# Query, key and value projections from high and low float32r parts in three products

### What is the reference?

```python
def attention(x, ctx, adj, mask):
    Q = heads(layernorm(x), Wq, bq)      # float32, [4, 512, 256] @ [256, 256]
    K = heads(ctx, Wk, bk)
    V = heads(ctx, Wv, bv)
    scores = Q @ K.T / 4 + adj           # 16 heads of 16 features
    scores = where(mask == 0, -inf, scores)
    return x + softmax(scores) @ V @ Wo.T + bo

x = attention(x, ctx, adj, mask)
return x + experts(layernorm(x))         # top-k routing, 16 experts, shared expert
```

### Which lines change?

The weights of q, k and v, the normed x and the context are kept as a high part (rounded to float32r) and a low part (the rest), and each product becomes three float32r products by the helper `exact`, which stood in the kernel already for the experts. ScalarE makes the high parts of the weights, of the first context and of xT; VectorE the low parts of the q and k weights and of xT; GpSimd the low part of the v weights, all low parts of the context, and the high parts of the later contexts. To make room there are 16 buffers of turned weights in place of 20 (the raw weights of q, k and v land in three of them) and two sets of q and k stacks in place of three, with the loads of the stacks moved to a later step.

```diff
@@ -36,9 +36,9 @@
 STORES = (len(Q_PART), 3)
 
 BATCH_STEPS = 64
-QK_RING = 3
+QK_RING = 2
 SP_RING = 13
-PT_SETS = 5
+PT_SETS = 4
 LAG = 7
 PV_AT, PV_EVERY = 5, 4
 BY_VECTOR = (1, 3, 6, 8, 12, 14)
@@ -50,7 +50,7 @@
 BY_TENSOR = 2
 
 
-START = [(-15, "xT", 0, "act", 4), (-15, "xT", 1, "act", 5), (-13, "k", 0, "act", 3), (-11, "q", 0, "act", 6),
+START = [(-15, "xT", 0, "dve", 4), (-15, "xT", 1, "dve", 5), (-13, "k", 0, "act", 3), (-11, "q", 0, "act", 6),
          (-10, "sk", 0, "act", 3), (-9, "sk", 1, "act", 4), (-8, "q", 1, "dve", 0), (-7, "sq", 0, "act", 5),
          (-6, "sq", 1, "act", 6)]
 START_LATER = [(4, "k", 1, "dve"), (6, "v", 0, "dve"), (8, "v", 1, "dve"), (11, "v", 2, "dve"), (14, "v", 3, "dve")]
@@ -83,7 +83,7 @@
             jobs += [Job(step, kind, 0, i, engine, False) for step, kind, i, engine in START_LATER]
         else:
             steps = (FIRST_PROJECTIONS if b == 1 else PROJECTIONS[:4]) + PROJECTIONS[4:]
-            kinds = [("xT", 0, "act"), ("xT", 1, "act"), ("q", 0, "dve"), ("k", 0, "dve"), ("q", 1, "dve"),
+            kinds = [("xT", 0, "dve"), ("xT", 1, "dve"), ("q", 0, "dve"), ("k", 0, "dve"), ("q", 1, "dve"),
                      ("k", 1, "dve"), ("v", 0, "dve"), ("v", 1, "dve"), ("v", 2, "dve"), ("v", 3, "dve")]
             for step, (kind, i, engine) in zip(steps, kinds):
                 jobs.append(Job(at + step, kind, b, i, engine, False))
@@ -197,9 +197,11 @@
 
         am0 = sb("am0", [P, QT, S], F32, att)
         va0 = sb("va0", [P, QT, H, 32], F32, att)
-        wq, wk, wv = [sb(f"w_{n}", [P, DC, D], F32, att) for n in "qkv"]
+        in_high = [sb(f"w_{n}_hi", [P, DC, D], F32R, att) for n in "qkv"]
+        in_low = [sb(f"w_{n}_lo", [P, DC, D], F32R, att) for n in "qkv"]
         ctx_sb = sb("ctx_sb", [P, DC, S], F32, att)
-        xlnT = sb("xlnT", [P, DC, S], F32, att)
+        ctx_hi, ctx_lo = [sb(f"ctx_{n}", [P, DC, S], F32R, att) for n in ("hi", "lo")]
+        xlnT_hi, xlnT_lo = [sb(f"xlnT_{n}", [P, DC, S], F32R, att) for n in ("hi", "lo")]
         q32 = [sb(f"q32_{i}", [P, S], F32, att) for i in range(2)]
         parts = [sb(f"parts{i}", [P, 3, S], BF16, att) for i in range(2)]
         mk = [sb(f"mk{i}", [P, S], F32, att) for i in range(2)]
@@ -213,6 +215,7 @@
         sp = [sb(f"sp{i}", [P, S], F32, att) for i in range(SP_RING)]
         mn = sb("mn", [P, SP_RING], F32, att)
         pt = [sb(f"pt{i}", [P, S], F32, att) for i in range(4 * PT_SETS)]
+        in_raw = [pt[12 + i][:, :].rearrange("p (c f) -> p c f", c=DC) for i in range(3)]
 
         att.close()
 
@@ -399,6 +402,11 @@
         s_x0 = [sem(f"first_x_in{i}") for i in range(2)]
         s_xn0 = sem("first_tiles_normed")
         s_cin = sem("ctx_in")
+        s_chi = sem("first_ctx_high")
+        s_clo = sem("ctx_low")
+        s_whigh = sem("input_weights_high")
+        s_wlow = [sem(f"w_{n}_low") for n in "qkv"]
+        s_xhi = sem("xT_high")
         s_mask = [sem(f"mask_in{i}") for i in range(2)]
         s_adj = sem("adj_in")
         s_adj0 = [sem(f"first_adj_in{i}") for i in range(3)]
@@ -517,7 +525,7 @@
 
             def load_ctx(b):
                 if b:
-                    wait_job(sp, "v", b - 1, 3)
+                    sp.wait_ge(s_clo, DC * b)
                 sp.dma_start(ctx_sb[:, :, :], ctxT.rearrange("(c p) t -> p c t", p=P)[:, :, S * b:S * b + S]).then_inc(s_cin, 16)
 
             def load_adj(b):
@@ -558,18 +566,18 @@
 
             for i in range(2):
                 sp.dma_start(x1[:, 2 * i:2 * i + 2, :], x_v[:, 2 * i:2 * i + 2, :]).then_inc(s_x0[i], 16)
-            sp.dma_start(wk[:, :, :], WkT.rearrange("(c p) f -> p c f", p=P)).then_inc(s_wk, 16)
+            sp.dma_start(in_raw[1], WkT.rearrange("(c p) f -> p c f", p=P)).then_inc(s_wk, 16)
             load_ctx(0)
             for i, src in enumerate((bq, bk)):
                 sp.dma_start(bqk[:, i, :], src.rearrange("(c p) -> p c", p=P), allow_slow_non_contiguous=True).then_inc(s_bqk, 16)
-            sp.dma_start(wq[:, :, :], WqT.rearrange("(c p) f -> p c f", p=P)).then_inc(s_w, 16)
+            sp.dma_start(in_raw[0], WqT.rearrange("(c p) f -> p c f", p=P)).then_inc(s_w, 16)
             for qt in range(2):
                 load_first_adj(qt)
                 load_mask(0, qt)
             load_first_adj(2)
             for qt in range(2, QT):
                 load_mask(0, qt)
-            sp.dma_start(wv[:, :, :], WvT.rearrange("(c p) f -> p c f", p=P)).then_inc(s_wv, 16)
+            sp.dma_start(in_raw[2], WvT.rearrange("(c p) f -> p c f", p=P)).then_inc(s_wv, 16)
             sp.dma_start(bv_b[:, :], bv.rearrange("(a f) -> a f", a=1).to_broadcast([P, D])).then_inc(s_wv, 16)
             load_x(1)
             for s in range(FIRST, LAST):
@@ -587,7 +595,6 @@
                     load_adj(1)
                     for k in range(2, 4):
                         store_parts(0, k)
-                    load_qk(2)
                     load_ctx(1)
                     sp.dma_start(bo_b[:, :], bo.rearrange("(a f) -> a f", a=1).to_broadcast([P, D])).then_inc(s_ws, 16)
                     sp.dma_start(wo[:, :, :], WoT.rearrange("(c p) f -> p c f", p=P)).then_inc(s_ws, 16)
@@ -606,8 +613,8 @@
                         load_mask(b, (2, 3, 26, 31).index(r))
                     if r in store_at:
                         store_parts(b, store_at.index(r))
-                if (s + 28) % 16 == 0 and QK_RING <= (s + 28) // 16 < 4 * B:
-                    load_qk((s + 28) // 16)
+                if (s + 15) % 16 == 0 and QK_RING <= (s + 15) // 16 < 4 * B:
+                    load_qk((s + 15) // 16)
                 b = s // BATCH_STEPS - 1
                 if b >= 0 and s % BATCH_STEPS == (31 if b == B - 1 else 44):
                     sp.wait_ge(s_xn, norm_n[2, b])
@@ -695,6 +702,21 @@
                 link(pool.tensor_copy(p[:, 1, :], q[:, :]))
                 pool.tensor_tensor(p[:, 2, :], q[:, :], p[:, 1, :], ALU.subtract).then_inc(s_parts, 1)
 
+            def ctx_low(b, c):
+
+                if b:
+                    pool.wait_ge(s_cin, 16 * (b + 1))
+                    wait_job(pool, "v", b - 1, 3)
+                    link(pool.tensor_copy(ctx_hi[:, c, :], ctx_sb[:, c, :]))
+                else:
+                    pool.wait_ge(s_chi, c + 1)
+                pool.tensor_tensor(ctx_lo[:, c, :], ctx_sb[:, c, :], ctx_hi[:, c, :].bitcast(F32), ALU.subtract).then_inc(s_clo, 1)
+
+            def value_weight_low():
+
+                pool.wait_ge(s_whigh, 3)
+                pool.tensor_tensor(in_low[2][:, :, :], in_raw[2], in_high[2][:, :, :].bitcast(F32), ALU.subtract).then_inc(s_wlow[2], 1)
+
             def build_am(b, qt):
 
                 m, signal, count = mask_place(b, qt)
@@ -765,14 +787,21 @@
                                                 base=-E * m, pattern=[[-1, P]], channel_multiplier=1))
                     link(pool.affine_select(out=earlier[:, :], in_=same_e[:, :], compare_op=ALU.is_gt, fill=0.0,
                                             base=0, pattern=[[1, P]], channel_multiplier=-1))
+                if s == -12:
+                    for c in range(DC):
+                        ctx_low(0, c)
                 if s == -1:
                     for qt in range(2):
                         build_am(0, qt)
                     for k in range(2, 4):
                         split(0, k)
+                if s == 0:
+                    value_weight_low()
                 if s == 20:
                     add_bias(0)
                 if 0 < b < B:
+                    if r in ((18, 19) if b == 1 else (4, 6)):
+                        ctx_low(b, (18, 19).index(r) if b == 1 else (4, 6).index(r))
                     if r in split_at:
                         split(b, split_at.index(r))
                     if r in (24, 28, 46, 50):
@@ -832,10 +861,6 @@
             def empty(j):
                 act.wait_ge(s_m, j.n + 1)
                 m = bank(j)
-                if j.kind == "xT":
-                    if j.b:
-                        wait_job(act, "k", j.b - 1, 1)
-                    i = act.activation(xlnT[:, j.i, :], m[:, :], ACT.Copy)
                 if j.kind in ("sk", "sq"):
                     i = act.activation((qs, ks)[j.kind == "sk"][0][:, j.i, :], m[0:6 * DH, :], ACT.Copy)
                 if j.kind == "aT":
@@ -852,6 +877,18 @@
                     i = act.activation(q32[n][:, :], m[:, :], ACT.Identity, bias=bias, scale=scale)
                 i.then_inc(s_done["act"], 1)
 
+            def xT_high(j):
+
+                act.wait_ge(s_m, j.n + 1)
+                if j.b:
+                    wait_job(act, "k", j.b - 1, 1)
+                act.activation(xlnT_hi[:, j.i, :], bank(j)[:, :], ACT.Copy).then_inc(s_xhi, 1)
+
+            def input_weight_high(i, signal, count):
+
+                act.wait_ge(signal, count)
+                act.activation(in_high[i][:, :, :], in_raw[i], ACT.Copy).then_inc(s_whigh, 1)
+
             def high_part(e, k, j):
 
```

(40 more changed lines are left out.)

### What does the profiler show before the change?

The page is one execution under the profiler, slowest core; times in us unless marked ns, Lnnn a source line. Parts: engine busy times, 40 slices in busy tenths (PEclk is TensorE's granted clock), DMA queues, the critical chain, the costliest instruction groups (busy, mean ns, idle before and its releaser), DMA issues.

```text
span 739.6 us, 14847 instructions
## 1 busy us (share of the span) xinstructions
PE 704.5 (95%) x5234; PEld 565.4 (76%) x5234; DVE 600.8 (81%) x1432; ACT 491.2 (66%) x828; POOL 241.9 (33%) x235
## 2 busy tenths in 40 slices
PE   7789999999999999998899998999999999999994
PEld 5455665656665666665677788999999999999994
DVE  4888998899789898985789729888888888888752
ACT  3688898878887898893421126666666666666641
POOL 7429607270445500024101211333333333333322
PEclk9999999999999999999999999999999999999997
DMA  7683555242452314000600147777777767777522
GB/s 259 193 227 107 150 157 133 76 132 55 138 147 65 76 41 129 30 1 1 199 30 1 44 167 221 208 204 204 205 204 207 202 200 199 199 200 204 166 43 28
DMA packets 78380, 100.80 MB, mean 136 GB/s; under 512 B 5744, under 2 KB 55280, under 8 KB 78320
## 3 DMA queue, kind: packets, MB, share of 16 engines
q1 hardware_dynamic: 72176, 91.65, 41.6%
q0 software_dynamic: 6144, 8.39, 6.5%
HBM read 82.20 MB, written 17.83 MB: 135 GB/s over the span
## 4 chain that ended last, share of the span: by engine, by line
PE 73%; DVE 12%; ACT 6%; issue 5%; POOL 1%; DMA 1%; SPq 1%; DVEq 0%; POOLq 0%; ACTq 0%
PE ps_t L1352 8%; PE ps_t L1442 7%; PE ps_t L1444 7%; PE ps_t L1443 7%; PE ps_u L1363 6%; PE ps_s L1335 5%; PE ps_s L1557 4%; PE ps_s L1556 4%; PE ps_s L1558 4%; ACT sp L823 3%; PE ps_m L1352 3%; PE ps_u L1444 2%; PE ps_u L1442 2%; PE ps_u L1443 2%; DVE sp L997 2%
## 5 line engine op out<-in xcount | busy, mean ns | idle before, releaser
L823 ACT ACTIVATE sp<-sp,mn 128x512 f32<-128x512 f32 x256 | 181.5, 723 | 40.1 <-DVE mn L997 39.3
L997 DVE CUSTOM_DVE_ANT_0 sp<-ps_s,am 128x512 f32<-128x512 f32 x256 | 172.0, 685 | 26.8 <-PE ps_s L1335 26.0
L1352 PEld LDWEIGHTS ps_t<-ident,sp 128*128 128x128 f32 x776 | 91.9, 141 | 54.6 <-issue 20.7
L1352 PE MATMUL ps_t<-ident,sp 128*128 128x128 f32 x776 | 117.8, 276 | 2.9 <-DVE pt L1005 1.1
L1442 PE MATMUL ps_t<-x_hi,w_hi 128*128 128x256 f32 x384 | 111.4, 290 | 0.8 <-DVE x L1105 0.5
L1444 PE MATMUL ps_t<-x_hi,w_lo 128*128 128x256 f32 x384 | 108.9, 284 | 0.0
L1443 PE MATMUL ps_t<-x_lo,w_hi 128*128 128x256 f32 x384 | 108.9, 284 | 0.0
L794 POOL DMA_INDIRECT xg<-xn_rows,idx x32 | 40.4, 1262 | 208.0 <-DVE wt L1265 203.1
L1335 PE MATMUL ps_s<-ks,qs 96*128 96x512 bf16 x256 | 97.4, 382 | 3.7 <-DMA ks<-k_parts 1.9
L963 ACT ACTIVATE gl<-ps_t 128x256 f32<-128x256 f32 x96 | 36.9, 384 | 78.1 <-PE ps_t L1444 77.1
L368 DVE TENSOR_TENSOR w_lo<-raw,w_hi 128x1024 fp32r<-128x1024 f32 x64 | 77.9, 1218 | 0.0
(11 more groups left out here) (260 smaller groups left out, 1545.9 us busy)
## 6 DMA issues: line engine op xcount, KB each, us to landing
raw<-in_WgT SPq DMA_DIRECT2D x32, 512.0 KB, 3.8
raw<-in_WuT SPq DMA_DIRECT2D x32, 512.0 KB, 3.8
wd<-in_WdT SPq DMA_DIRECT2D x32, 512.0 KB, 4.3
q_stacks<-parts SPq DMA_DIRECT2D x48, 128.0 KB
qs<-q_stacks SPq DMA_DIRECT2D x15, 384.0 KB, 4.5
mk<-in_mask SPq DMA_DIRECT2D x14, 256.0 KB, 5.8
k_parts<-parts SPq DMA_DIRECT2D x24, 128.0 KB
am<-in_adj SPq DMA_DIRECT2D x3, 1024.0 KB, 7.5
```

The source lines that it names most:

```text
L823: act.activation(sp[u % SP_RING][:, :], sp[u % SP_RING][:, :], ACT.Exp, bias=mn[:, u % SP_RING:u % SP_RING + 1], scale=-1.0).then_inc(s_ex ...
L997: dve.tensor_tensor_reduce(sp[u % SP_RING][:, :], ps_s[u % 3][:, :], am[b % 2][:, qt, :], 1.0, LARGEST, ALU.add, ALU.min, mn[:, u % SP_RIN ...
L1352: i = pe.transpose(turn_bank[s][:, P * qt:P * qt + P], sp[(4 * h + qt) % SP_RING][:, P * kt:P * kt + P], ident[:, :])
```

### How fast was the old version?

| what | value |
| --- | --- |
| time, median of 3 runs | 742.64 us |
| profiled execution, its own time and its span | 741.64 us, 739.6 us |
| TensorE busy, over the span | 704.5 us (95%) |
| VectorE busy | 600.8 us (81%) |
| ScalarE busy | 491.2 us (66%) |
| GpSimd busy | 241.9 us (33%) |
| chain that ended last, by engine | PE 73%, DVE 12%, ACT 6%, issue 5% |
| adding the mask (L997, 128x512), mean of 256 | 685 ns |

### What was expected?

TensorE was taken to set the pace from about 50 us to attention's end. A gain of 6.5 us against a 6.0 us start wait and 0.7 us of subtractions gave +0.2 us: 742.8 us, 8 in 10 between 739.0 and 747.0.

### What happened to the run time?

Change in run time: +1.1%.

The changed kernel takes 750.54 us (median of 4 runs, 747.81 to 751.64) against 741.9 us in the same comparison: a ratio of 1.0112, 95% interval 1.0073 to 1.0151. The forecast was 742.8 us, from 739.0 to 747.0.

A forecast was written before the change was run, and what follows sets the result against it.

The forecast's parts named there:

- A wait of about 6 us for the v weights: At the start: TensorE waits for GpSimd's low part of the v weights behind the splits; score 8 some 6 us late.
- The beginning before the first score should hardly move: Kernel start up to score 0: claimed to hardly move, with no term in the sum.
- Products that save 7.6 us of TensorE: Attention, batches 1 to 3: 24 q or k chunks and 12 v jobs, 0.21 us less each, 7.6 us removed.
- The price of 0.108 us for 256 columns: Product cost from the expert stage, 556 matmuls in 60.00 us; put a q or k chunk at about 0.65 us.
- 6.5 us of gain that reach the end: Attention from about 50 us: of 7.6 us taken from TensorE, 6.5 us booked as gain.
- The deduction for VectorE's six subtractions: Attention: VectorE gets six more subtractions of about 0.7 us, so 6.5 us of the 7.6 are booked.
- Shorter rings without a wait: Shorter rings of buffers and stacks bring no wait, as pieces are freed before the step that refills them.
- 0.7 were forecast: After score 8, up to 50 us: two new subtractions on the nearly full VectorE cost up to 0.7 us more.
- The slower case that the prediction named: VectorE, at 87%, swallows half of TensorE's gain while the 6 us stay: about 747 us; slower by over 0.3% had 0.30.

### Why was the prediction wrong?

The main cause of the loss: the changed kernel prepares its first batch later, on the chain that everything behind it waits for, and the largest piece is GpSimd's order of work. It makes the low part of the v weights (36.22 to 37.5 us) behind its two splits, in which it cuts q and k of the first batch into three bf16 parts, and TensorE waits 7.57 us for it. With that one operation put ahead of the splits the kernel took 745.22 us in place of 750.54 (742.4 before the change). With that and GpSimd's low parts of the first context put behind the norming of x it took 742.76 us, which can't be told from the kernel before. All of the loss is at the start: the first product with V came 11.5 us later (57.73 us against 46.23), and in all variants with the three products attention then ran from there to its end in 289.3 to 289.5 us, against 292.15 before. "Score 0" and "score 8" below are the scores of attention's steps 0 and 8.

- **A wait of about 6 us for the v weights: right.** Argued from the splits' place in the kernel before, it came where it was forecast. From score 0 to score 8 the changed kernel took 16.32 us and the kernel before 9.31, so 7.0 us more. Not all of it would go with the wait: with the wait removed score 8 came 5.67 us earlier and then waited 2.78 us for the transfer of the stacks, itself late by the start's delay.
- **"The beginning before the first score should hardly move": wrong, the step that failed first.** It was put at nothing, with no reason given, and score 0 came 3.57 us late; as the splits hang on the same chain, everything behind it came late too. The products of k began 2.59 us later (12.80 against 10.21) and their emptying 3.62 later (15.75 against 12.13); from there to score 0 nothing more was lost. In the first of these steps two engines met. While GpSimd subtracted the context's parts (8.60 to 11.14 us), VectorE's four norming operations took 3.77 us, against 1.39 before; apart they took 1.39 again. The Trainium skill has the rule, in "SBUF — State Buffer", section "SBUF: two separate sides": VectorE and GpSimd share a pair of SBUF ports as an exclusive lock; of two instructions that need it the one that starts first holds it to its end, and the other is blocked. The traces agree where GpSimd subtracts: with batch 0 left in float32 three VectorE operations on 128x4 took 1.23, 1.19 and 1.18 us beside GpSimd's subtractions of 1.27, 1.26 and 1.26, and 0.16 each in the kernel before. They do not show it beside GpSimd's conversion of a mask: VectorE's low part of the q weights took 0.68 us there, and 1.79 beside the subtractions. Putting the two engines' work apart gave score 0 only 0.35 us, since k then waited for the context's low part; with batch 0 left in float32 score 0 was at 20.05 us, as before. The 3.57 us are thus the price of making parts at all before the first score, and the meeting of the two engines is only one form of it.
- **TensorE's clock was taken as given: wrong.** The granted clock was 1.00 in the first 50 us before the change, and 0.83 (0 to 20 us) and 0.77 (20 to 50 us) after. TensorE had stood still for 2.80 us before the first turns of x, and its next products, to 16 us, ran at the lower of its two levels (1.2 GHz): 0.43 us from one 512-column product to the next, and 0.23 at the upper (2.4 GHz). Six products of k took 2.7 us (12.80 to 15.51) in place of about 6 x 0.23 = 1.4 (an estimate). That the standing still brought the lower level is not shown: with both of GpSimd's operations moved TensorE stood for 1.94 us at that place and the clock from 10 to 20 us was 0.97, and in another run with the same start it stood for 1.61 us and the clock was 0.66. Nor was the clock's share of the loss isolated in a run of its own.
- **Products that save 7.6 us of TensorE: too much.** The price of 0.108 us for 256 columns was a mean over a stretch of the expert stage; where the products stand in attention, one follows the other after 0.118 (256 columns) or 0.23 us (512 columns). From score to score a chunk of q or k (half of a job's products) saves 0.16 us and a v job 0.14, where 0.21 was forecast for each: 24 x 0.16 + 12 x 0.14 = 5.5 us.
- **6.5 us of gain that reach the end: wrong, 2.9 were measured.** TensorE's busy share (59.90 of 60.00 us) was read as "TensorE alone sets the pace". Of the 5.5 us saved about half arrived. With 16.7 us taken from TensorE in batches 1 to 3 (one product in place of three) attention became 9.1 us shorter, 55%, and TensorE's waits for PSUM banks that VectorE and ScalarE had not moved out grew from 3.2 us (three products) to 9.4 (one) in sum. The deduction for VectorE's six subtractions had the wrong reason: cut to one column they changed the distance by 0.03 us.
- **Shorter rings without a wait: held.** With 16 buffers and two sets of stacks attention behind the first product with V was 2.9 us shorter than with 20 and three, and between 70 and 330 us of the changed kernel neither ScalarE nor VectorE is listed as waiting for a free buffer of turned weights, nor TensorE for the stacks (only the queue that refills the stacks waits for TensorE). The three products with the longer rings were not run.
- **The sum.** Forecast -6.5 + 6.0 + 0.7 = +0.2. Measured +3.6 (to score 0), +7.0 (to score 8), +0.9 (to the first product with V; 0.7 were forecast), -2.9 (the rest) = +8.6 us. Of the 8.4 us between the two, 3.6 are the beginning, 3.6 the gain that did not come, 1.0 the longer wait and 0.2 the rest. The slower case that the prediction named, 747 us, kept the 6 us and halved the gain (its own terms add up to 746.1), which is what happened; what it lacked is the delay before score 0.

### What carries over to other kernels?

Work that is cheap in the steady state can be dear at the start, where every operation stands on one chain: follow the new operation back to the place where its engine's program has it, and put it ahead of what waits for transfers. When work is moved to GpSimd, look at which operations of VectorE with SBUF operands fall into the same microseconds, above all small ones on which others wait. A busy share of over 99% doesn't say that time taken from that engine comes out at the end: here about half did.

### What did the runs show of the hardware that was not expected?

- Beside a subtraction of GpSimd on 128x512 some VectorE operations end only when GpSimd's does, however small they are: 128x4 elements took 1.18 to 1.23 us in place of 0.16, and the low part of the q weights, with both inputs in SBUF, 1.79 us in place of 0.68. Not all are held: the masked scores, with one input in PSUM, took 0.67 to 0.69 us beside GpSimd's splits between 29 and 32 us of the changed kernel, the statistics of x (one input, in SBUF) 0.42 us there and also away from them, and the 0.68 us stand beside a conversion of a mask by GpSimd (1.95 us).
- Three float32r products of 512 columns are only 0.16 us shorter than the float32 product that they replace (1.35 and 1.51 us from score to score).
- The landing of the k stacks at the start moves by 2 to 3 us between executions: score 8 ran behind it at 31.34 us in one profiled run (a wait of 0.16 us), and at 33.46 and 33.99 (3.13 and 3.77 us) in two others whose start is the same.
